# Three feed-forward weight loads issued earlier on GpSimd's queue, in an eight-core fused two-layer kernel

## The chip, the cores and the metric

The kernel runs on all eight cores of one Trainium2 chip, each with its own share of the rows. The metric is device time in microseconds (us) of the slowest core. Engines are named as in the profile: PE is TensorE's matmul, PEld its weight load, DVE VectorE, ACT ScalarE, POOL GpSimd, SP SyncE.

## The reference

Cut to what matters (layer norms are without weights, `jax.nn` functions shortened):

```python
h = tok_kernel(log_dt, Lambda, x)            # state-space mixer, (16, 128, 1024)
h = concatenate([h, txt], axis=1)            # + 77 text rows of 1024
h = h + layernorm(h) @ (w0 * blockmask0).T   # layer 0, projection, 1024 x 1024
xf = layernorm(h).astype(bfloat16)           # layer 0, feed-forward in int8 values
qg, sg = quant(xf * inv_gate); qu, su = quant(xf * inv_up)
gate, up = (qg @ w_gate.T) * sg * s_wgate, (qu @ w_up.T) * su * s_wup
inter = clip(silu(gate) * up, -10, 10)
qi, si = quant(inter * inv_inter)
h = h + (qi @ w_down.T) * si * s_wdown
h = h + layernorm(h) @ (w1 * blockmask1).T + bias   # layer 1, projection
h = h + nf4_ffn(layernorm(h))                # layer 1, 2752 hidden, 4-bit codes + low rank
```

A block mask is on where the sum of the integers of a 32 x 32 block is above zero.

## The kernel before

Each core has 410 rows (154 text rows, 256 token rows), in four tiles: tile 0 (128 text rows), tile 1 (26 text rows, `NARROW`), tiles 2 and 3 (token rows made by the mixer). `hs` holds them through all layers. `layers` does everything up to layer 1's projection (to about 184 us of the span), `nf4_forward` the last feed-forward.

The order of every engine's work in `layers` is written by hand: the table `PLACE` (L132) gives each kind of task a number per tile or chunk, and `in_places` (L768) runs an engine's tasks in the order of these numbers. An engine executes strictly in that order; semaphores only make it wait. The numbers of one kind mean nothing across engines except by these waits.

What the steps around the change are:

- **SP** (L797 to L831) issues nearly all loads on one queue, in order: masks and weights 0 to 7 of layer 0 in turn (L400, L407, 512 KB each), `ig` and `iu` (L801), masks 8 to 11 of layer 1, `sg`, `su`, `ii`, masks 12 to 15, then weights 8 to 15 of layer 1, each of which waits until the mask that lies in the same place has been summed.
- **ACT** sums each mask (`sum_mask`, L409; its instruction is L411) as it lands and spreads the sum (L418), between the work of the tiles: `take_rows` (L669) takes a token tile out of the mixer's PSUM, `normalise` (L1013) writes the normalised rows `xn`, `copy_rows` (L1029) copies the turned rows to `xnt`, `normalise_ffn` (L1036) writes `xb`. The summing of mask 8 stands at place 412, that of mask 9 at 458, the normalising of tile 2 at 479.
- **PE** turns `xn` (`turn_rows`, L1177), does the mixer's products (L687), the projection (L1244 for tile 0, L1235 for tile 1, L1248 for tiles 2 and 3), turns the quantised rows (L1202), and the gate and up products (L1273) and the down product (L1283). Tile 2's turning stands at place 492, behind the mixer's second half (452).
- **POOL** makes the inverse roots (L1103, L1106), the smoothing products (`smooth`, L1115, L1116), and masks off layer 1's weights (L443). It also issues the three feed-forward weight loads, `load_ffn` (L1092): gate, up and down weights, fp32 in HBM (16 KB a row of 128) and fp16 in SBUF (8 KB a row), on GpSimd's own queue. Ahead of them it waits for weight 6 of layer 0. The first gate product waits for `gate_loaded`, the up product for `up_loaded`, the first down product for `down_loaded`.

Of the kernel before, what the change touches and what calls it, by code (L numbers as in the profile page):

```python
# [84 lines left out]
def nf4_chain():  # L85
# [74 lines left out]
    "smooth": (510, 631, 787, 1034),  # L160
    "silu_table": (530,),
    "amax_and_scales": (541, 662, 819, 1066),
    "load_ffn": (553,),
    "to_integers": (573, 695, 851, 1098),
    "turn_quantised": (617, 739, 898, 1156),
    "copy_turned": (628, 754, 911, 1185),
# [1533 lines left out]
```

## Time and profile before

| what | us |
|---|---|
| median of 3 runs | 447.75 (447.38 to 513.93) |
| the profiled execution | 446.83 |
| its span (core 0, the slowest) | 445.0 |
| spans of the other cores | 440.0 to 442.0 |
| granted TensorE clock, mean, each core | 0.978 to 0.982 |
| PE busy | 409.5 (92%) |
| DVE / ACT / POOL busy | 333.9 / 293.0 / 183.7 |

Times in the rows count from the start of core 0's span where no other core is named. In a timeline a row is start, duration, engine, line, operation, out<-in, shape, count, and in brackets the idle time of the engine before it and what ended it. In the rows on DMAs the last number is the time from issue to landing; "packets" are what the 16 DMA engines moved one at a time.

### The profile page before, as it was taken

What the parts mean: (1) busy time and instruction counts of PE and PEld (TensorE: products, weight loads), DVE (VectorE), ACT (ScalarE), POOL (GpSimd) and SP (SyncE); (2) the same over time, 40 slices, a digit from 0 to 9 for tenths busy, and PEclk for the clock granted to TensorE, in tenths of its full rate; (3) what the DMA queues carried; (4) which work ended last, traced back from release to release, by engine and by line L of the source; (5) the groups of instructions that cost most, each with busy time, mean ns of one, the idle gap of its engine ahead of it and who ended that gap; (6) DMA issues with size and microseconds to landing.
All of it is one profiled execution on the core that took longest, in us unless ns stands there. A gap on an engine that the chain in (4) does not pass through costs nothing.

```text
span 445.0 us, 5029 instructions; the slowest of 8 cores (440.0 to 445.0 us)
## 1 busy us (share of the span) xinstructions
PE 409.5 (92%) x1748; PEld 221.5 (50%) x1748; DVE 333.9 (75%) x499; ACT 293.0 (66%) x360; POOL 183.7 (41%) x126
## 2 busy tenths in 40 slices
PE   1587789999988999979999999999999999999995
PEld 2445544444444545635555555555455555555552
DVE  7888755676886776799999899878999989940000
ACT  4796669662446434498999799779999896820000
POOL 1300155668674653223555446444645454450000
PEclk9869989999999999989999999999999999999999
DMA  7999949990043130299979999999999999200000
GB/s 180 331 326 333 301 94 173 239 357 11 0 132 152 47 96 1 75 240 233 211 191 233 183 187 189 199 211 219 212 221 208 214 232 227 73 20 14 6 19 20
DMA packets 23009, 73.55 MB, mean 165 GB/s; under 512 B 3613, under 2 KB 5149, under 8 KB 22599
## 3 DMA queue, kind: packets, MB, share of 16 engines
q1 hardware_dynamic: 22119, 69.67, 63.5%
q0 software_dynamic: 432, 3.15, 4.4%
q10 hardware_dynamic: 432, 0.41, 0.3%
q8 instruction: 14, 0.23, 0.3%
q14 instruction: 12, 0.10, 0.1%
HBM read 74.68 MB, written 1.68 MB: 172 GB/s over the span
## 4 chain that ended last, share of the span: by engine, by line
PE 79%; DVE 8%; ACT 4%; POOL 3%; issue 3%; DMA 2%; SPq 0%; DVEq 0%; POOLq 0%
PE acc L1566 27%; PE acc L1520 26%; PE ly_pO L1248 12%; PE ly_pO L1244 3%; DMA w_attn<-in_am 2%; PE ly_pO L1273 2%; PE ly_pO L687 2%; PE ly_pR L1177 1%; PE acc L1542 1%; PE ly_pO L1235 1%; DVE ly_st L865 1%; PE ly_pO L1283 1%; DVE nf_work L346 1%; PE acc L1532 1%; POOL ly_late L1129 1%
## 5 line engine op out<-in xcount | busy, mean ns | idle before, releaser
L332 ACT ACTIVATE nf_work<-nf_work,ident_offs 128x1024 f32<-128x1024 f32 (+1 forms) x129 | 130.1, 1061 | 15.0 <-DVE nf_work L346 13.8
L346 DVE SCALAR_TENSOR_TENSOR nf_work<-nf_codes,nf_work 128x1024 f32<-128x1024 int32 (+1 forms) x114 | 126.8, 1169 | 0.2 <-ACT nf_work L332 0.2
L1520 PE MATMUL acc<-w_gu,w_attn 128*128 128x410 f32 x240 | 86.9, 518 | 0.0
L1520 PEld LDWEIGHTS acc<-w_gu,w_attn 128*128 128x128 f32 x240 | 45.5, 193 | 37.0 <-issue 37.0
L1566 PE MATMUL acc<-nf_x,un_pool 128*128 128x410 f32 x176 | 61.5, 508 | 0.0
L1566 PE MATMUL acc<-nf_x,w_attn 128*128 128x410 f32 x176 | 61.0, 507 | 0.0
L367 POOL TENSOR_TENSOR w_attn<-w_attn,un_pool 128x1024 f32<-128x1024 f32 x16 | 38.7, 2418 | 52.5 <-DVE w_attn L346 52.5
L1248 PE MATMUL ly_pO<-w_attn,ly_xnt 128*128 128x512 f32 x128 | 56.6, 595 | 0.3 <-ACT ly_xnt L1029 0.3
L1566 PEld LDWEIGHTS acc<-nf_x,un_pool 128*128 128x128 f32 x176 | 33.2, 190 | 28.0 <-issue 27.3
L1566 PEld LDWEIGHTS acc<-nf_x,w_attn 128*128 128x128 f32 x176 | 33.4, 190 | 27.3 <-issue 27.3
L332 ACT ACTIVATE nf_work<-nf_codes,ident_offs 128x1024 f32<-128x1024 int32 (+1 forms) x38 | 41.6, 1095 | 1.2 <-DVE w_attn L346 0.4
L1482 DVE SCALAR_TENSOR_TENSOR nf_o<-acc,bd,hs 128x128 f32<-128x128 f32 (+2 forms) x24 | 7.2, 355 | 45.6 <-PE acc L1566 43.3
L1248 PEld LDWEIGHTS ly_pO<-w_attn,ly_xnt 128*128 128x128 f32 x128 | 23.8, 190 | 27.9 <-issue 27.7
L1103 POOL TENSOR_TENSOR ly_mv<-ly_mv,ly_mhalf 128x1 f32<-128x1 f32 x16 | 11.0, 686 | 60.5 <-DVE ly_mv L873 60.4
L1520 PE MATMUL acc<-w_gu,un_pool 128*128 128x410 f32 x96 | 34.0, 510 | 0.0
L1244 PE MATMUL ly_pO<-w_attn,ly_xnt 128*128 128x512 f32 x64 | 31.2, 639 | 0.0
L367 POOL TENSOR_TENSOR w_attn<-w_attn,nf_absmax 128x1024 f32<-128x1024 f32 x8 | 18.9, 2359 | 23.3 <-DVE w_attn L346 23.3
L367 POOL TENSOR_TENSOR un_pool<-un_pool 128x1024 f32<-128x1024 f32 x8 | 18.9, 2361 | 19.4 <-DVE un_pool L346 19.4
L346 DVE SCALAR_TENSOR_TENSOR w_attn<-nf_codes,nf_work 128x1024 f32<-128x1024 int32 (+1 forms) x20 | 23.3, 1164 | 4.1 <-ACT nf_work L332 4.1
L1520 PEld LDWEIGHTS acc<-w_gu,un_pool 128*128 128x128 f32 x96 | 17.9, 189 | 14.5 <-issue 14.5
L346 DVE SCALAR_TENSOR_TENSOR un_pool<-nf_codes,nf_work 128x1024 f32<-128x1024 int32 (+1 forms) x18 | 20.9, 1160 | 3.9 <-ACT nf_work L332 3.9
L865 DVE BATCH_NORM_STATS2 ly_st<-hs 128x6 f32<-128x512 f32 x30 | 19.2, 684 | 4.0 <-POOL hs L1133 3.3
(201 smaller groups left out, 557.1 us busy)
## 6 DMA issues: line engine op xcount, KB each, us to landing
nf_codes<-in_codes SPq DMA_DIRECT2D x30, 512.0 KB, 10.0
un_pool<-in_absmax SPq DMA_DIRECT2D x48, 256.0 KB, 8.7
w_attn<-in_am SPq DMA_DIRECT2D x16, 512.0 KB, 17.7
w_attn<-in_aw SPq DMA_DIRECT2D x16, 512.0 KB, 16.9
nf_absmax<-in_absmax SPq DMA_DIRECT2D x28, 256.0 KB, 9.9
w_attn<-in_codes SPq DMA_DIRECT2D x6, 512.0 KB, 8.4
nf_codes<-in_codes SPq DMA_DIRECT2D x8, 384.0 KB, 10.3
un_pool<-in_absmax SPq DMA_DIRECT2D x10, 192.0 KB, 10.0
```

The source lines that it names most:

```text
L332: nc.scalar.activation(work[:, 0:n], (codes if i == 0 else work)[:, 0:n], ACT.Prelu, scale=scale, bias=offs[:, i:i + 1], alpha=leak).then_ ...
L346: nc.vector.scalar_tensor_tensor(out=(slots[u % len(slots)] if last else work)[:, 0:n], in0=codes[:, 0:n], scalar=offset, in1=work[:, 0:n] ...
L367: nc.gpsimd.tensor_tensor(top, top, absmax[:, 0:n], ALU.mult).then_inc(unpacked, 1)
L687: last = nc.tensor.matmul(ps[half][2 * B * g:2 * B * (g + 1), a * NB:(a + 1) * NB], m1[:, h, a], e2[:, h], start=(r == 0), stop=(r == 1))
L865: last = v.bn_stats(sums[:, 6 * half:6 * half + 6], hs[:, t, HALF * half:HALF * (half + 1)])
L1103: G.tensor_tensor(mv[n][t][:, 3:4], mv[n][t][:, 2:3], mhalf[:], ALU.pow).then_inc(root_ready, 1)
L1244: last = mm(o[:, half], x[:, k], w[:, k, HALF * half:HALF * (half + 1)], start=(k == 0), stop=(k == KC - 1))
L1248: last = mm(o[:, half], x[:, k], w[:, k, HALF * half:HALF * (half + 1)], start=(k == 0), stop=(k == KC - 1))
L1273: last = mm(o[:, half], x[:, k], w[:, k], start=(k == 0), stop=(k == KC - 1))
L1482: add = lambda to, y, tokens: v.scalar_tensor_tensor(out=to, in0=y, scalar=bd[:, n:n + 1], in1=tokens, op0=ALU.add, op1=ALU.add)
L1520: last = mm(y, w[:, k * P:(k + 1) * P], xt[:, k], start=(k == 0 and (not odd or u == 1)), stop=(k == KC - 1 and odd))
L1566: last = mm(y, w[:, k * P:(k + 1) * P], x2[:, j], start=(j == 0), stop=(j == HJ - 1))
```

## The change

One number of `PLACE` changes: `load_ffn`, which was at 553, behind `smooth` of tile 0 (510), is at 300, behind the inverse root of tile 1 (177) and ahead of that of tile 2 (470).

```diff
     "silu_table": (530,),
     "amax_and_scales": (541, 662, 819, 1066),
-    "load_ffn": (553,),
+    "load_ffn": (300,),
     "to_integers": (573, 695, 851, 1098),
```

The function that it places is unchanged:

```python
pool.wait_ge(prep["w_loaded"][KC - 2], 16)
...
G.dma_start(rows(wg), io["wg"][:]).then_inc(gate_loaded, 16)
G.dma_start(rows(wu), io["wu"][:]).then_inc(up_loaded, 16)
G.dma_start(rows(wd[:]), io["wd"][:]).then_inc(down_loaded, 16)
```

GpSimd's instructions from the first inverse roots to the smoothing of the second tile, before (-) and now (+); `ly_mv_n` are the moments of four norms' tiles, L1103 and L1106 an inverse root, L1115 and L1116 the smoothing, L1096 to L1098 the three loads:

```order
 L1103 TENSOR_TENSOR ly_mv_1<-ly_mv_1,ly_mhalf 128x1
 L1106 TENSOR_TENSOR ly_mv_1<-ly_mv_1 128x1
+L1096 DMA w_gu<-in_wg 128x4096
+L1097 DMA w_gu<-in_wu 128x4096
+L1098 DMA ly_wd<-in_wd 128x4096
 L1103 TENSOR_TENSOR ly_mv_2<-ly_mv_2,ly_mhalf 128x1
 L1106 TENSOR_TENSOR ly_mv_2<-ly_mv_2 128x1
...
 L1115 TENSOR_TENSOR ly_xsg<-ly_xb,ly_ig 128x1024
 L1116 TENSOR_TENSOR ly_xsu<-ly_xb,ly_iu 128x1024
-L1096 DMA w_gu<-in_wg 128x4096
-L1097 DMA w_gu<-in_wu 128x4096
-L1098 DMA ly_wd<-in_wd 128x4096
 L1103 TENSOR_TENSOR ly_mv_1<-ly_mv_1,ly_mhalf 128x1
 L1106 TENSOR_TENSOR ly_mv_1<-ly_mv_1 128x1
```

The three loads, with the wait ahead of them, have moved past two inverse roots and the first smoothing. Nothing moves on PE, DVE, ACT or SP.

## Rows read from the trace of the kernel before

**Rows 1.** The page: busy time, share of the span and instructions of each engine.

```profile
PE 409.5 (92%) x1748; PEld 221.5 (50%) x1748; DVE 333.9 (75%) x499; ACT 293.0 (66%) x360; POOL 183.7 (41%) x126
```

**Rows 2.** The chain of waits, 53 to 60 us (start, us, what).

```profile
53.66 3.56 issue
...
57.87 1.90 PE ly_pR L1177 x8
```

**Rows 3.** GpSimd's timeline: its long wait and the first of the three loads.

```profile
51.79 0.55 POOL L1103 TENSOR_TENSOR ly_mv<-ly_mv,ly_mhalf 128x1 f32<-128x1 f32 x1 [33.10 <-DVE ly_mv L873]
...
59.89 0.75 POOL L1096 DMA_DIRECT2D w_gu<-in_wg  x1
```

**Rows 4.** The page: GpSimd's queue (packets, MB, share of 16 engines' span).

```profile
q0 software_dynamic: 432, 3.15, 4.4%
```

**Rows 5.** SP's queue: issue of weight 6, masks 8 to 11, layer 1's weights.

```profile
14.87 1.20 SPq L407 DMA_DIRECT2D w_attn<-in_aw  x1
...
22.32 6.82 SPq L400 DMA_DIRECT2D w_attn<-in_am  x4
...
47.35 28.84 SPq L407 DMA_DIRECT2D w_attn<-in_aw  x8
```

**Rows 6.** DMA issues to landing: weight 6 (window 14.9:16.0), mask 8 (22.35:23.35).

```profile
w_attn<-in_aw SPq DMA_DIRECT2D x1, 512.0 KB, 19.6
...
w_attn<-in_am SPq DMA_DIRECT2D x1, 512.0 KB, 19.5
```

**Rows 7.** Stretches: busy PE, PEld, DVE, ACT, POOL, then clock, DMA share, GB/s.

```profile
59.90:62.30 2.40, 2.40 (x40) 1.21 (x36) 1.62 (x4) 2.38 (x4) 1.81 (x4) 0.84 0.02 7
62.40:64.40 2.00, 2.00 (x30) 0.97 (x23) 0.51 (x2) 1.99 (x4) 0.00 (x0) 1.00 1.00 172
```

**Rows 8.** DMA in the window 36.6:41.8, SP's queue alone (packets, MB, share).

```profile
q1 hardware_dynamic: 488, 1.78, 102.6%
```

**Rows 9.** DMA in the window 66:78, both queues at once (packets, MB, share).

```profile
q0 software_dynamic: 212, 1.53, 83.1%
q1 hardware_dynamic: 134, 0.51, 16.9%
```

**Rows 10.** ScalarE's timeline, 45 to 66 us.

```profile
46.12 1.05 ACT L411 ACTIVATE w_attn<-w_attn 128x1024 f32<-128x1024 int32 x1
...
48.74 0.32 ACT L418 ACTIVATE un_pool<-un_pool 128x32 f32<-128x32 f32 x1 [1.48 <-DVE un_pool L636]
49.67 1.02 ACT L1029 ACTIVATE ly_xnt<-ly_pR 128x1024 f32<-128x1024 f32 x1 [0.61 <-PE ly_pR L1177]
...
52.64 1.24 ACT L1013 ACTIVATE ly_xn<-hs,ly_mv 128x1024 f32<-128x1024 f32 x1 [0.91 <-POOL ly_mv L1106]
54.33 1.24 ACT L1036 ACTIVATE ly_xb<-hs,ly_mv 128x1024 bf16<-128x1024 f32 x1 [0.45 <-POOL ly_mv L1106]
...
65.45 1.13 ACT L1040 ACTIVATE ly_xsg<-ly_xsg,ly_iv 128x1024 f32<-128x1024 f32 x1
```

**Rows 11.** Core 3: mask 8's landing, and PE's turning of tile 2.

```profile
21.56 6.93 SPq L400 DMA_DIRECT2D w_attn<-in_am  x4
...
w_attn<-in_am SPq DMA_DIRECT2D x1, 512.0 KB, 19.3
...
54.42 1.97 PE L1177 MATMUL ly_pR<-ident_offs,ly_xn 128*128 128x128 f32 x8
```

**Rows 12.** VectorE's timeline, at 36 and at 61.5 us.

```profile
36.20 1.22 DVE L679 TENSOR_TENSOR un_pool<-un_pool 128x1024 f32<-128x1024 f32 x1
...
61.51 0.17 DVE L927 RECIPROCAL ly_iv<-ly_sc 128x2 f32<-128x2 f32 x1
```

**Rows 13.** PE's timeline: tile 0's up product, the next tile's gate product.

```profile
80.68 1.89 PE L1273 MATMUL ly_pO<-w_gu,ly_quT 128*128 128x512 f16 x8
...
85.44 1.89 PE L1273 MATMUL ly_pO<-w_gu,ly_qgT 128*128 128x512 f16 x8 [1.09 <-DVE ly_quT L935]
```

**Rows 14.** The page: the load of the up weights, issue to landing.

```profile
w_gu<-in_wu POOLq DMA_DIRECT2D x1, 1024.0 KB, 18.5
```

## The prediction

> **What bounds the kernel now.** I read the page first: PE is busy 92% of the span, so what makes PE wait or slow costs time nearly one for one [rows 1]. Next the chain of waits around the change: it runs through PE, with one hole of 3.56 us at 53.66, in the mixer's second half, which the profile puts down to nothing ("issue"); from 57.87 PE turns tile 2 and is then dense [rows 2]. Last the queues: which load lands when, and who would wait for it. The three loads are issued at 59.89 [rows 3], where the DMA engines had nothing to do (share 0.02) [rows 7]: the gap between the masks, which were all issued early, and layer 1's weights.
>
> **What the change does.** It removes and adds no instruction. It moves three issues and a wait for weight 6 to a place where POOL is idle: before 51.79 it waits 33.10 us for VectorE, from 18.7 on [rows 3]. Weight 6 is issued at 14.87 and lands 19.6 us later, at 34.5 [rows 5, 6]. So the issues happen at 34.5 instead of 59.9, 25 us earlier. Behind the wait on POOL stands only the inverse root of tile 2, due at 51.8, so the wait itself costs nothing; the issues (0.75 us the first [rows 3]) leave a place that is not in the chain: worth 0.
>
> **What the loads' readers gain: nothing.** The tightest is the up load: issued 0.75 behind the first, it lands 18.5 us later, at about 79.1, and is read at 80.68, without a wait (no bracket in the row) [rows 13, 14]. Earlier weights have no one who waits for them.
>
> **What the loads cost the others.** The queue of GpSimd moved its 432 packets in 4.4% of sixteen engines' span [rows 4]: 0.044 x 445 = 19.6 us of all 16 DMA engines, 27 packets per engine. In the old place it began in an empty stretch. In the new place the engines are full with SP's queue: from 36.6 to 41.8 their share is 1.03 [rows 8], and every load in flight there is pushed back by what the new packets take.
>
> How the two queues share an engine is seen where both had work, 66 to 78: 212 packets of GpSimd's to 134 of SP's [rows 9], so at least one of q0 for each of q1. A q0 packet takes 0.831 x 12 x 16 / 212 = 0.75 us, a q1 packet there 0.242 us; alone, at 36.6 to 41.8, a q1 packet takes 1.026 x 5.2 x 16 / 488 = 0.175 us.
>
> When does q0 start? After its issue at 59.89 the engines stood still until about 62.3 (share 0.02) and were full from 62.4 [rows 7]: 2.5 us. So it starts at 34.5 + 2.5 = 37.0.
>
> The load that matters is **mask 8**, the first of layer 1. It is issued at 22.32 and lands 19.5 us later, at 41.8 [rows 5, 6]. Between 37.0 and 41.8 SP's queue moves 4.8 / 0.175 = 27 packets per engine, and at one for one these let all 27 q0 packets pass. So mask 8 lands 19.6 us later at the least, and 27 x (0.242 - 0.175) = 1.8 us more at the most, if mixed packets are slower: 61.4 to 63.2, I take 62.3.
>
> ACT, in its fixed order, sums mask 8 at 46.12 [rows 10], right behind `take_rows`, and everything behind waits with it. From the landing on ACT needs, back to back: two sums of 1.05 and their read-out, a spread of 0.32, a copy of turned rows (0.93 from its start to the next one's) and the normalising of tile 2, 1.24 [rows 10]: 4.6 us, neighbours overlapping by 0.1. Mask 9 lands before its sum's turn, as the next 512 KB of the queue. So PE starts to turn tile 2 at 62.3 + 4.6 = 66.9 instead of 57.87 (its first row begins at 57.80): **+9.1 us**. Of 20.5 us of delay 11.4 are absorbed, by mask 8's own slack (41.8 to 46.1, 4.3 us), by ACT's waits up to `xn` (1.48, 0.61 and 0.91) and by the hole of PE (3.56), which now lies in PE's waiting.
>
> What follows. PE is dense from there, and its work depends on ACT and DVE, whose work moves by the same 9.1. One thing moves more: `xb` starts at 54.33, 3.5 us ahead of PE's turning, and will start with it, so the scales of tile 0, ready at 61.7 [rows 12], come 12.5 later instead of 9.1. ACT takes them up at 65.45 [rows 10], 3.8 us after they are ready, which covers the 3.4 just so. The masks behind mask 9 come one every 1.6 us (512 KB at 330 GB/s), far ahead of ACT's need for them. Layer 1's weights, once slowed by q0, find it empty; nobody waited for them, so that is 0. The clock: PE restarts after 12 us of idling at half clock (1.2 GHz), as it did after the hole (0.84 in the stretch 59.9 to 62.3 [rows 7]). That loss is in the old time too; I put the difference at 0, with 0 to +2 as bounds (a few us more at half speed).
>
> The other cores: core 3's mask 8 lands at 21.56 + 19.3 = 40.9, and it turned tile 2 at 54.42 [rows 11]. There the delay is 40.9 + 20.5 + 4.6 - 54.4 = 11.6, and its end 441.8 + 11.6 = 453.4, against 445.0 + 9.1 = 454.1 on core 0. So the slowest stays about where core 0 puts it.
>
> **Sum.** 446.83 + 9.1 = 455.9 for an execution like the profiled one. That one lies 0.9 below the median of 447.75, so I expect a median of 456.8: slower by 2.02%, on the very edge of what a measurement of this kernel can tell from no change (2%, 9 us). The term's own bounds: 8.2 without the slower packets, 12 with all of them and 2 us of clock; as medians, 455.9 to 459.8.
>
> **Rivals.**
>
> 1. *The loads start late and mask 8 gets past them (no change).* Place: the three issues at 34.5. Mask 8 can be 11.4 us late for free, that is 15 q0 packets per engine; so if q0 starts after 41.8 - 15 x 0.175 = 39.2 instead of 37.0, nothing is lost: 447.8. Partly late gives 0 to 9 us. For it: the 2.5 us from issue to first packet are one sample. Against: POOL is free, and in the old place the engines had no break between the three loads. The Trainium skill (SBUF — State Buffer, Who interferes with whom) has a rule for it: a VectorE copy or tensor_scalar in its two-port mode keeps GpSimd from writing descriptors until it ends, a tensor_tensor does not. VectorE is in a tensor_tensor at 36.2 to 37.4 [rows 12], so by that rule the start isn't held up; no run so far shows it either way.
>
> 2. *SP's queue has the better share when it is deep.* If q1 got two packets for each of q0, 13 or 14 q0 packets (10.4 us) would be ahead of mask 8: inside its 11.4 us of slack, so 448. Against: SP issued eight of layer 1's weights from 47 to 76 [rows 5], so its queue had work at 66 to 78, and the share was 1.6 to 1 the other way [rows 9].
>
> 3. *More than the mask.* The instruction stream comes through the same engines: the hole of 3.56 us on PE is such an unexplained stop, and behind 0.75 us packets each such stop gets longer; with the clock at half for longer, after 12 us of idling, one or two more stops of that size add 3 to 6 us: 460 to 463. Against: ACT and DVE show none in this stretch.
>
> 4. *Faster.* It needs someone who waited for q0's traffic at 60 to 87. The next gap of PE behind the first gate and up products is 1.09 us, ended by VectorE and not by a DMA [rows 13]; all of it would give 446.7.
>
> **Chances.** The sum as worked out 0.58 (0.35 above the 2% line, 0.23 below it, since it lies on it), rival 1 0.14, rival 2 0.06, rival 3 0.17, rival 4 0.05. Slower by over 2%: 0.35 + 0.17 = 0.52; within 2%: 0.23 + 0.14 + 0.06 = 0.43; faster 0.05. The range of 8 in 10 takes in rivals 1 and 2 and the near part of rival 3: 447.7 to 461; left out are rival 4 and half of rival 3. The likeliest case's own range is 455.9 to 459.8.
>
> **What the profile of the changed kernel would show.** Right: L1096 issues at about 34.5, GpSimd's queue at work from 37 to about 62, mask 8 lands at 61 to 63; ACT has one wait of 15 us or more, ended by the DMA of `in_am`, ahead of L411; PE waits for it at L1177 until 66 to 67; the DMA share is low behind 80 us; from tile 2's turning to the end all is as before. Wrong: mask 8 lands before 53 (rivals 1 and 2), or ACT's wait is shorter than 12 us, or the time from tile 2's turning to the end (387.2 us now) changes by over 1 us (rivals 3 and 4).

## The result, and the profile after

The changed kernel took 451.39 us (median of 8 runs; 450.24 the fastest), the kernel before 448.94 (8 runs): ratio 1.0071, 95% interval 1.0036 to 1.0106. That is slower by 0.7%, about 3.2 us, beyond doubt but inside what counts as no change at 2%. The prediction said 456.8, +9.1 us. In some executions a part of the cores, or all, have a granted clock below 0.93 instead of 0.96 or more, and the time is 470 us and more: the ratios leave these executions out, except those of e13 and e15 (0.9977 and 1.0008), which had no others and are not used here, and "the mean core" below is the mean span of the cores at 0.96 or more, over all executions of a kernel on one chip.

The spans of the profiled execution, core by core:

```profile
core 0: 448.1 us, clock 0.972
core 1: 446.5 us, clock 0.973
core 2: 444.4 us, clock 0.974
core 3: 447.9 us, clock 0.971
core 4: 447.3 us, clock 0.976
core 5: 443.7 us, clock 0.978
core 6: 448.5 us, clock 0.972
core 7: 445.5 us, clock 0.975
```

Before, they were 440.0 to 442.0 on seven cores and 445.0 on core 0. So core 0, from which the prediction was read, lost 3.1 us, and the seven others lost 1.7 to 7.3: the slowest core is now core 6, which was at 441.2. The page of core 6, against [rows 1, 4]:

```profile
PE 410.5 (92%) x1748; PEld 222.1 (50%) x1748; DVE 333.4 (74%) x499; ACT 293.2 (65%) x360; POOL 183.9 (41%) x126
...
q0 software_dynamic: 432, 3.15, 4.2%
...
PE 74%; DMA 10%; DVE 6%; ACT 4%; POOL 3%; issue 2%; SPq 0%; DVEq 0%; POOLq 0%; ACTq 0%
```

The work is the same; DMA is 10% of the chain that ended last, against 2% in core 0's page of the kernel before, and most of it is one load of a mask. GpSimd's timeline on core 6, against [rows 3]:

```profile
33.99 0.75 POOL L1096 DMA_DIRECT2D w_gu<-in_wg  x1 [14.95 <-DMA w_attn<-in_aw]
```

The first issue stands where it was expected, behind weight 6; the two others follow at 34.73 and 35.26. Then the DMA engines of core 6, in windows 35:38, 38:40 and 40:50 (packets, MB, share of 16 engines), each group of lines one window, against [rows 8, 9]:

```profile
q1 hardware_dynamic: 278, 1.00, 101.7%
...
q0 software_dynamic: 27, 0.22, 62.9%
q1 hardware_dynamic: 78, 0.30, 52.0%
...
q0 software_dynamic: 171, 1.27, 77.6%
q1 hardware_dynamic: 175, 0.62, 23.1%
```

To 38 there is not one packet of GpSimd's queue, 4 us after the issue (the first is at 38.24); from there on the two queues take turns, 171 packets to 175. ScalarE's timeline on core 6, against [rows 10]:

```profile
51.35 1.06 ACT L411 ACTIVATE w_attn<-w_attn 128x1024 f32<-128x1024 int32 x1 [7.28 <-DMA w_attn<-in_am]
...
58.49 1.06 ACT L411 ACTIVATE w_attn<-w_attn 128x1024 f32<-128x1024 int32 x1 [4.67 <-DMA w_attn<-in_am]
59.46 0.19 ACT L411 ACTIVATION_READ_ACCUMULATOR w_attn<-w_attn 128x1 f32 x1
59.55 1.22 ACT L1013 ACTIVATE ly_xn<-hs,ly_mv 128x1024 f32<-128x1024 f32 x1
```

Not one wait of 15 us but two, 7.28 for mask 8 and 4.67 for mask 9, which the prediction had "before its sum's turn". The chain of waits of core 6, 30 to 75 us (start, us, what), against [rows 2], names mask 9:

```profile
22.99 35.48 DMA w_attn<-in_am
...
59.64 1.14 ACT ly_xn L1013
60.78 0.14 issue
60.92 1.94 PE ly_pR L1177 x8
62.86 4.67 PE ly_pO L1235 x64
```

PE's timeline has the same hole, on core 0 and then on core 6:

```profile
61.00 1.94 PE L1177 MATMUL ly_pR<-ident_offs,ly_xn 128*128 128x128 f32 x8 [3.87 <-ACT ly_xn L1013]
```

```profile
60.92 1.94 PE L1177 MATMUL ly_pR<-ident_offs,ly_xn 128*128 128x128 f32 x8 [6.26 <-ACT ly_xn L1013]
62.79 4.74 PE L1235 MATMUL ly_pO<-w_attn,ly_xnt 128*32 128x256 f32 x64
...
82.68 1.89 PE L1273 MATMUL ly_pO<-w_gu,ly_qgT 128*128 128x512 f16 x8
84.41 1.89 PE L1273 MATMUL ly_pO<-w_gu,ly_quT 128*128 128x512 f16 x8
```

Core 0 turns tile 2 3.2 us later than before, and from there to its end takes 448.1 - 61.0 = 387.1 us, as before (387.2). Core 6 turned it at 53.44 before, 7.5 us earlier than now. Its rows of the kernel before show a thing that core 0's didn't have:

```profile
53.44 1.09 PE L1177 MATMUL ly_pR<-ident_offs,ly_xn 128*128 128x128 f32 x8
54.46 3.66 PE L1235 MATMUL ly_pO<-w_attn,ly_xnt 128*32 128x256 f32 x64
...
73.27 1.89 PE L1273 MATMUL ly_pO<-w_gu,ly_qgT 128*128 128x512 f16 x8
78.03 1.90 PE L1273 MATMUL ly_pO<-w_gu,ly_quT 128*128 128x512 f16 x8 [2.87 <-DMA w_gu<-in_wu]
```

In the kernel before, core 6 waited 2.87 us for the up weights. With the loads issued early, no core waits for them. Core 6's account, from these rows: tile 2's turning comes 7.5 later; up to the gate product 1.9 more are lost (21.76 against 19.83 us), since turning and narrow projection take 1.94 + 4.74 instead of 1.09 + 3.66; gate product to up product gives back 3.0 (1.73 against 4.76); the rest is 0.9 longer (364.1 against 363.2). Sum +7.3, the difference of the spans. The 1.9 is the clock; from the end of the narrow projection to the gate product core 6 takes 15.15 us both times. The stretches (busy PE, PEld, DVE, ACT, POOL, granted clock, DMA share, GB/s) of before, then after:

```profile
53.40:58.00 4.60, 4.60 (x75) 2.84 (x72) 1.22 (x1) 3.67 (x5) 4.20 (x2) 1.00 0.38 142
```

```profile
60.90:67.40 6.50, 6.48 (x72) 3.81 (x72) 2.28 (x2) 5.48 (x7) 4.25 (x2) 0.68 0.98 304
```

The same 72 matmuls ran at 2.4 GHz before, where PE had idled 1.35 us, and partly at 1.2 GHz now, behind 2.73 and 6.26 us of idling with 0.42 us of work between them.

The slowest core and the mean core don't tell the same. The mean core took 447.5 us here (44 spans). On the one chip where the changed kernel ran again next to the kernel before (e14), it took 446.4 us (36 spans) against 442.3 (90 spans), and the two of its executions with all cores at 0.96 or more took 450.29 and 452.69. So a core loses 4 us or more on average, and the time of the slowest 3.2: in many executions of the kernel before one or two cores lie well behind the others, at 446 to 449 beside 440 to 442, and set the time there.

### The profile page after: what moved, and what is told of

It is laid out like the page before. It is cut to its first block, busy times and chain, and to the rows that moved or that the text cites. A ratio compares the mean times of both kernels' runs of the same rounds, so it can differ in the third digit from the quotient of the medians.

```text
span 448.5 us, 5029 instructions; the slowest of 8 cores (443.7 to 448.5 us)
## 1 busy us (share of the span) xinstructions
PE 410.5 (92%) x1748; PEld 222.1 (50%) x1748; DVE 333.4 (74%) x499; ACT 293.2 (65%) x360; POOL 183.9 (41%) x126
## 4 chain that ended last, share of the span: by engine, by line
PE 74%; DMA 10%; DVE 6%; ACT 4%; POOL 3%; issue 2%; SPq 0%; DVEq 0%; POOLq 0%; ACTq 0%
PE acc L1566 27%; PE acc L1520 26%; PE ly_pO L1248 12%; DMA w_attn<-in_am 10%; PE ly_pO L1273 2%; PE ly_pR L1177 1%; PE acc L1542 1%; PE ly_pO L1235 1%; DVE ly_st L865 1%; PE ly_pO L1283 1%; DVE nf_work L346 1%; ACT w_attn L411 1%; PE acc L1532 1%; POOL ly_late L1129 1%; ACT ly_xn L1013 1%
## 5 line engine op out<-in xcount | busy, mean ns | idle before, releaser
L332 ACT ACTIVATE nf_work<-nf_work,ident_offs 128x1024 f32<-128x1024 f32 (+1 forms) x129 | 130.1, 1061 | 12.6 <-DVE nf_work L346 11.4
L1566 PE MATMUL acc<-nf_x,un_pool 128*128 128x410 f32 x176 | 61.5, 508 | 0.0
L1566 PEld LDWEIGHTS acc<-nf_x,un_pool 128*128 128x128 f32 x176 | 33.2, 190 | 28.0 <-issue 27.3
L1103 POOL TENSOR_TENSOR ly_mv<-ly_mv,ly_mhalf 128x1 f32<-128x1 f32 x16 | 11.0, 688 | 41.0 <-DVE ly_mv L873 41.0
L411 ACT ACTIVATE w_attn<-w_attn 128x1024 f32<-128x1024 int32 x16 | 16.8, 1048 | 13.0 <-DMA w_attn<-in_am 13.0
```

What stands on the lines that cost most here:

```text
L332: nc.scalar.activation(work[:, 0:n], (codes if i == 0 else work)[:, 0:n], ACT.Prelu, scale=scale, bias=offs[:, i:i + 1], alpha=leak).then_ ...
L411: nc.scalar.activation(masks[k].bitcast(F32), masks[k], ACT.Copy, accum_out=sums[:, k:k + 1]).then_inc(summed, 1)
L1103: G.tensor_tensor(mv[n][t][:, 3:4], mv[n][t][:, 2:3], mhalf[:], ALU.pow).then_inc(root_ready, 1)
L1566: last = mm(y, w[:, k * P:(k + 1) * P], x2[:, j], start=(j == 0), stop=(j == HJ - 1))
```

## The experiments

Edits are against the changed kernel, unless it is said that they are against the kernel before. Ratios are to the kernel before, with 95% intervals. e1 to e15 are the runs' labels; "the gain" and "the loss" are the two sides of the change, the wait for the up weights that it removes and the late masks.

**When GpSimd's packets begin (e2, e5).** The loads wait for weight 5, or for weight 7, instead of weight 6.

```diff
-                pool.wait_ge(prep["w_loaded"][KC - 2], 16)
+                pool.wait_ge(prep["w_loaded"][KC - 3], 16)   # e2; KC - 1 in e5
```

> The changed kernel, but the three early loads wait for weight 5 of layer 0 and not for weight 6, so they start 3 to 4 us earlier. Theory A: then all 27 packets per engine are ahead of mask 8, which lands 20 us late, at 61 to 63, mask 9 1.5 us behind it, PE turns tile 2 at 65 to 67 and the time rises to 455 to 458 (ratio 1.018 to 1.022), which is what the prediction had for the change itself. If the start of the queue is not what decides (rival: the queues share otherwise when SP's is deep): about as the change, 1.007.

> The changed kernel, but the three early loads wait for weight 7 of layer 0, 2.6 us later than weight 6. Theory A: GpSimd's queue starts at 41 on most cores, just ahead of mask 8's undisturbed landing; mask 8 lands 0 to 4 us late and mask 9 9 to 11 us late, at 51 to 54, so PE turns tile 2 at 54 to 57 as in the kernel before: ratio 0.998 to 1.003. Rival (what costs is the overlap of the queues as such, wherever it falls): 1.005 to 1.008, as the change.

With weight 5: 453.74 us, ratio 1.0132 (1.0095 to 1.0169). With weight 7: 0.9963 (0.9913 to 1.0013). ScalarE and PE on core 0 with weight 5:

```profile
59.21 1.06 ACT L411 ACTIVATE w_attn<-w_attn 128x1024 f32<-128x1024 int32 x1 [15.44 <-DMA w_attn<-in_am]
...
61.59 1.04 ACT L411 ACTIVATE w_attn<-w_attn 128x1024 f32<-128x1024 int32 x1
...
64.00 1.94 PE L1177 MATMUL ly_pR<-ident_offs,ly_xn 128*128 128x128 f32 x8 [8.70 <-ACT ly_xn L1013]
```

And with weight 7:

```profile
49.32 1.05 ACT L411 ACTIVATE w_attn<-w_attn 128x1024 f32<-128x1024 int32 x1
...
51.25 1.24 ACT L1013 ACTIVATE ly_xn<-hs,ly_mv 128x1024 f32<-128x1024 f32 x1 [0.79 <-POOL ly_mv L1106]
...
62.94 1.06 ACT L411 ACTIVATE w_attn<-w_attn 128x1024 f32<-128x1024 int32 x1 [2.70 <-DMA w_attn<-in_am]
```

The first is the picture that was predicted for weight 6: one wait of 15 us, mask 9 in time behind it, 64.00 - 59.21 = 4.8 us from the landing to the turning (4.6 predicted). There the issue stands at 29.0, early enough for all of the 432 packets (431 from 33.2 on to 59 by the DMA view) to pass ahead of mask 8. With weight 7, whose issue is at 35.3, masks 8 and 9 are in time and only a later mask is waited for. Some 6 us of start time lie between +1.3% and -0.4%: the start decides. Neither expectation was met in full. With weight 5 the time fell some 2 us short of what was expected. With weight 7 the queue started at 38.3 to 40.0 over the cores and not at 41, yet mask 9 landed at 43.0 to 46.5 and not at 51 to 54, and the ratio lies below the expected range.

**What delays the start (e7).** SP issues `ig`, `iu` and all behind them only when weight 7 has landed, so that little of SP's work is left in the DMA engines when GpSimd issues (a stop of SP's queue, for this measurement alone).

```diff
+            sp.wait_ge(prep["w_loaded"][KC - 1], 16)
```

> The changed kernel, with SP waiting for weight 7 of layer 0 before it issues ig, iu and the masks of layer 1. So when GpSimd issues its loads, SP's queue holds only mask 7 and weight 7. It is a look at one thing: the time from the issue on GpSimd to its queue's first packet, 1.4 to 2.5 us where the engines were empty (before) and 3.9 to 4.4 us where they were full (after). If the descriptors already in the engines are what the new queue waits behind: about 2 to 3 us, since the rest of SP's queue is shorter than 2.6 us. If it is GpSimd (15 us idle, or VectorE's work at that time): still 4 us or more. The total is of no interest; it will be longer, since the masks come late.

One execution, 456.13 us. The issue on core 0, then its DMA engines in the windows 30:32.3 and 32.3:33.3:

```profile
30.96 0.75 POOL L1097 DMA_DIRECT2D w_gu<-in_wg  x1 [12.99 <-DMA w_attn<-in_aw]
...
q1 hardware_dynamic: 157, 0.55, 63.4%
...
q0 software_dynamic: 14, 0.11, 124.0%
q1 hardware_dynamic: 9, 0.02, 6.1%
```

The first packet comes 1.4 us after the issue here, and 1.4 to 2.8 on all eight cores, against 3.9 to 4.4 on all cores of the changed kernel. The traces of the other runs sort the same way. Where 11 or 12 of SP's loads were issued and had not landed when GpSimd issued (the changed kernel, e1 to e3, e5, e6, e8, e11, e14, e15), the lag was 3.9 to 4.9 us on every core. Where there were none to four (the kernel before, e4, e7, e9, e10, e12, e13), it was 1.4 to 3.3 us. What counts is how much of SP's queue is outstanding, not how busy the engines are: on core 6 of e9, issue at 51.55, their share was 1.01 and the lag 2.03 (columns as in [rows 7]):

```profile
51.50:53.50 2.00, 0.00 (x0) 0.00 (x0) 0.00 (x0) 1.24 (x1) 1.95 (x5) 1.00 1.01 287
```

Nor is it VectorE. On core 2 of e3 it stood idle from 32.55 to 34.58, with the issue at 32.80, and the first packet still came at 37.32, 4.5 us behind the issue; on core 2 of the kernel before it was busy for nine tenths of the lag, which was 1.45. The rows of core 2 of e3:

```profile
32.80 0.75 POOL L1096 DMA_DIRECT2D w_gu<-in_wg  x1 [14.49 <-DMA w_attn<-in_aw]
34.58 1.23 DVE L435 SCALAR_TENSOR_TENSOR w_attn<-acc,w_attn 128x1024 f32<-128x1024 f32 x1 [2.03 <-PE acc L424]
```

**Which loads cost (e1, e6).** The gate load alone, or the gate and up loads, go early; the others stay in the old place.

```diff
-    "load_ffn": (300,),
+    "load_ffn": (300, 553),
...
+                for dst, src, loaded in (loads[:1] if t == 0 else loads[1:]):   # e1; [:2], [2:] in e6
```

> The changed kernel with only the gate load early; the up and down loads stay behind the first smoothing. Theory A (each GpSimd packet that gets into the queue ahead of mask 9 pushes it back; the start of tile 2 waits for mask 9): 9 packets per engine instead of 27 are early, so mask 9 lands about 7 us late, at 50, before ACT has a use for it; PE turns tile 2 at about 57.8 on core 0 and the time is that of the kernel before, ratio 1.000 +- 0.003. Rival B (the early place itself costs, by the wait or by the issue on GpSimd): still 1.005 or more. Rival C (any early traffic costs, by slower instruction loads or the clock): a third of the loss, about 1.002.

> The changed kernel with the gate and up loads early and the down load behind the first smoothing. Theory A: 18 packets per engine are early and all but none of them are through before mask 9, which then lands 14 us late at 56 to 58, a microsecond or two earlier than in the changed kernel; PE turns tile 2 at 58 to 60: ratio 1.002 to 1.006. Rival (a cost per load or per byte, linear): two thirds of the loss, 1.005; no loss from one load alone (seen) and full loss from three would then be out of line.

Gate alone: 445.67 us, 0.9963 (0.9936 to 0.9991), the one version whose interval lies wholly below 1, and just below the range that was expected. Gate and up: 0.9968 (0.9928 to 1.0008), where 1.002 to 1.006 was expected. On core 0 of e6, ScalarE waits for both masks, 4.40 and 1.79 us:

```profile
50.28 1.06 ACT L411 ACTIVATE w_attn<-w_attn 128x1024 f32<-128x1024 int32 x1 [4.40 <-DMA w_attn<-in_am]
...
54.54 1.06 ACT L411 ACTIVATE w_attn<-w_attn 128x1024 f32<-128x1024 int32 x1 [1.79 <-DMA w_attn<-in_am]
```

Still tile 2's turning is at 54.8 to 57.2 over the cores, against 57.3 to 61.2 with all three. The mean core took 441.3 us with the gate load alone (442.5 before on that chip), 442.8 with two loads (442.4 before), and some 4 us more than before with all three. So the cost isn't in proportion to the packets: the last third costs most, since the delay is paid only behind the slack. And the missed expectation had left out the other side, PE's wait for the up weights, which an early up load removes. e6 with the wait for weight 7 (e8) gave 1.0001 (0.9943 to 1.0058), and its mean core took 442.1 us (442.0 before): the 0.993 to 0.997 that was expected didn't come.

> The gate and up loads early behind weight 7 of layer 0 instead of weight 6, the down load behind the first smoothing. Theory A with the second part that the runs so far suggest (what the early loads gain is PE's wait for the up weights, which in the kernel before falls on most cores in some executions): mask 9 lands at 46 or a little before, no wait of consequence on ACT, up weights there by 58; ratio 0.993 to 0.997. If the gain is not from the up load: 1.000.

**ScalarE's fixed order.** The sums of masks 8 and 9 go behind tile 2's normalising (places 499 and 500), in the changed kernel (e3) and, as a control, in the kernel before (e4).

```diff
-    "sum_mask": (99, 143, 172, 197, 231, 273, 313, 340, 412, 458, 544, ...
+    "sum_mask": (99, 143, 172, 197, 231, 273, 313, 340, 499, 500, 544, ...
-    "spread_sum": (156, 158, 195, 210, 244, 286, 326, 352, 439, 527, ...
+    "spread_sum": (156, 158, 195, 210, 244, 286, 326, 352, 501, 527, ...
```

> The changed kernel, with the sums of masks 8 and 9 and the spreading of mask 8's sum moved on ACT behind the normalising for the feed-forward of tile 0, into its idle stretch. The early loads stay. Theory A: mask 9 still lands at 57 to 59, but nothing of tile 2 waits behind it; PE turns tile 2 when its own code is there (54 to 58) and the time is that of the kernel before, ratio 0.998 to 1.002. Rival C (contention slows PE's instruction loads or the clock by itself): the loss stays, 1.004 or more.

> Control for the run before it: the kernel before with the same move of the sums on ACT. Theory A: ACT had idle time in either place, so 0.998 to 1.002; if the run before it gains by the move itself and not by the escape from the mask, this one gains too (below 0.997).

e3: 1.0001 (0.9970 to 1.0032); e4: 1.0004 (0.9969 to 1.0040). The same move is worth nothing without the early loads and takes the 0.7% away with them. In the mean core e3 still lies 0.9 us above the kernel before (443.4 against 442.5), and e4 doesn't (442.4). Tile 2's turning is back at 53.1 to 56.7; on core 0 PE then waits one step later, again through mask 9:

```profile
54.63 1.09 PE L1177 MATMUL ly_pR<-ident_offs,ly_xn 128*128 128x128 f32 x8
...
58.83 1.06 ACT L411 ACTIVATE w_attn<-w_attn 128x1024 f32<-128x1024 int32 x1 [3.51 <-DMA w_attn<-in_am]
...
62.07 8.83 PE L1248 MATMUL ly_pO<-w_attn,ly_xnt 128*128 128x512 f32 x16 [2.75 <-ACT hs L669]
```

With mask 9's sum moved on to place 520 (e11) there was no ratio; the profiled execution took 449.2 us and the mean core 443.5 against 442.0 before, so this is no better than e3. ScalarE then waits for later masks, up to 2.5 us.

> The changed kernel with mask 8's sum behind the feed-forward normalising (as in the sums-late run) and mask 9's sum still further back, behind the copy of tile 2's turned rows and the second take_rows. In the sums-late run PE still waited up to 2.8 us ahead of L1248 for the copy that stood behind mask 9's sum. Theory A: now nothing of tile 2 waits for a mask; PE starts L1248 right behind L1235, mask 9's sum costs ACT 1 us where it is dense: ratio 0.996 to 1.000. If it stays at 1.000 to 1.003, the rest of the loss is elsewhere.

**The other side: who waits for the up weights.** Against the kernel before, with the loads ahead of the first smoothing (place 490, some 6 us earlier) or behind the second tile's inverse root (place 625):

```diff
-    "load_ffn": (553,),
+    "load_ffn": (490,),   # e9, e12, e13; 625 in e10
```

> The kernel before with the three loads at place 490, ahead of the first smoothing and not behind it: issued at 52 to 54, about 5 us earlier, long after masks 8 and 9 have landed. It isolates the gain. If PE's wait for the up weights is the gain: up weights land by 74, no core waits for them, ratio 0.994 to 0.998. If the early place gains in another way, this has no part of it: 1.000.

> The kernel before with the three loads at place 625, behind the second tile's inverse root: issued at 64 to 68, 8 us later. If the margin of the up weights in the kernel before is 1.5 us or less, PE waits 6 to 9 us ahead of L1273's second half or its first on every core, and the ratio is 1.012 to 1.020. If the up load has room (as the prediction took it from core 0's row): below 1.005.

Place 490 (e9): 0.9969 (0.9928 to 1.0010); the mean core took 440.9 us against 442.0 before. Its issue is past masks 8 and 9, and PE waits for the up weights on no core; the profiled spans are 438.0 to 442.5. Place 625 (e10) gave one time to be compared, 454.71, and no ratio; its mean core took 449.5 us. Its PE waits for the up load 3.9 to 7.1 us on every core, and on four cores also for the gate load, up to 3.7; on core 1:

```profile
78.26 1.89 PE L1273 MATMUL ly_pO<-w_gu,ly_qgT 128*128 128x512 f16 x8 [0.74 <-DMA w_gu<-in_wg]
87.25 3.59 PE L1273 MATMUL ly_pO<-w_gu,ly_quT 128*128 128x512 f16 x8 [7.10 <-DMA w_gu<-in_wu]
```

The profile of e4, whose loads stand where they stood before, has that wait on six cores; on core 2:

```profile
82.13 3.42 PE L1273 MATMUL ly_pO<-w_gu,ly_quT 128*128 128x512 f16 x8 [3.78 <-DMA w_gu<-in_wu]
```

So in the kernel before the wait is there in one execution and on one core, and not on the next. Four more runs, on another chip, repeated place 490 (e12, e13), the change (e14) and weight 7 (e15):

> The same kernel as in the place-490 run, whose interval still held 1. If its gain is PE's wait for the up weights, which costs the kernel before about 0 to 4 us in one execution and nothing in another: ratio 0.994 to 0.998 again, with times that lie closer together than those of the kernel before. If that ratio was chance: 1.000.

> Place 490, the gain alone: ratio 0.994 to 0.998 against before. If the gain is not real: 1.000.

> The changed kernel on the same chip: gain and loss together, ratio 1.004 to 1.010.

> The wait on weight 7 on the same chip: the gain without the loss, within 0.002 of place 490 and 0.008 to 0.013 below the changed kernel. If the loss were not from the start of the queue, it would lie with the changed kernel.

None of the four gave a ratio to be used, so the mean core is what is left, and it resolves more than the ratios did:

| on this chip | mean core, us | spans |
|---|---|---|
| before, beside e12 | 442.3 | 56 |
| before, beside e13 to e15 | 442.3 | 90 |
| place 490, e12 | 440.9 | 28 |
| place 490, e13 | 441.2 | 52 |
| weight 7, e15 | 442.0 | 40 |
| weight 6, the change, e14 | 446.4 | 36 |

The mean of one execution's cores scatters by about 1 us from execution to execution, so by an estimate from this scatter each row is good to 0.2 to 0.4 us. Place 490 gains 1.1 to 1.4 us here and 1.1 in e9, three times the same way; the change loses 4.1 against the kernel before and 5.2 against place 490, which has the gain and not the loss. Weight 7 keeps 0.3 us of the gain (0.5 in e5); it lies 0.8 above place 490 and 4.4, or 1.0%, below the change, as was expected for e15.

## Why the prediction was wrong

*The issue, and POOL's wait at no cost*: right (33.99 on core 6, and nobody waited for GpSimd).

*"What the loads' readers gain: nothing"*: failed. It was read from core 0 alone, the latest core at that point, whose up load landed 1.6 us ahead of its use. Core 6 waited 2.87 us for it. Rival 4 asked the right question and looked for the answer on the same core. In the versions that lose the wait without delaying mask 9 much (e1, e9, e12, e13), that is worth 1.1 to 1.4 us of the mean core, and 0.3 to 0.4% by the ratios of e1 and e9.

*One q0 packet for each of q1*: right, 171 to 175 (q0 is GpSimd's queue, q1 SP's). The Trainium skill (DMA: Bandwidth & Descriptors, Issuing engines are not separate DMA queues) has it that loads issued by different engines run on the same 16 DMA engines and interleave there. The trace agrees, with these counts.

*"2.5 us. So it starts at 37.0"*: this step made the error of size. The sample was taken where the engines stood still; behind a full queue it took 3.9 to 4.4 us, and packets began at 38.2 on core 6 and 39.1 on core 0. Mask 8 then had 12 to 14 q0 packets per engine in front of it and not 27, and landed at 51 instead of 62.3. Rival 1, "partly late", is what happened. The cause that it weighed and argued away, VectorE holding up GpSimd, isn't it: the lag goes with SP's outstanding loads and not with VectorE. Its threshold failed, since it looked at mask 8 alone: from a start at 39.2 on nothing was to be lost, but core 0 started at 39.1 and lost 3.2 us, through mask 9. And the start isn't the whole miss: in e2, where all packets do pass ahead of mask 8, the time rose by 1.3% and not by the 2.0% of the sum. There core 0's mask 8 landed 37.7 us behind its issue, 18.2 more than before (19.6 to 21.4 predicted), and the gain was left out.

*"Mask 9 lands before its sum's turn"*: failed, and for the same reason. When all q0 packets pass ahead of mask 8, mask 9 follows within 2 us, as e2 shows. When half of them do, mask 9's own packets each have one of GpSimd's ahead of them too: between the landings of masks 8 and 9 on core 6 the engines took 132 packets of q0 and 131 of q1, 7.2 us, and the rest stood ahead of mask 10. So it is mask 9 that sets tile 2's turning.

*Landing to turning 4.6 us, the slack absorbs the first part*: right in kind; 4.8 in e2 and, from mask 9's landing, 60.92 - 58.49 = 2.4 in the changed kernel, since only one sum and the normalising are left. The absorbing slack of 11.4 us was that of core 0 with its hole of 3.56 us (the parts that are listed add up to 10.9). The other cores turned tile 2 3.3 to 4.4 us earlier before, and so lost up to 7.5 us where core 0 lost 3.2. Core 3 was looked at, but only to see that it would not be the slowest.

*The clock, "the difference at 0, with 0 to +2 as bounds"*: right for core 0, which had half clock before as well (turning and narrow projection took 6.0 us before and 6.2 now). On core 6 it is 1.9 us, since it was the one core that had done these two at full clock before, in 4.7 us against 6.0 to 7.0 on the others.

*"387.2 us from turning to end"*: held on core 0 (387.1); on core 6, 387.8 became 387.6, but as the sum of a loss of 2.8 and a gain of 3.0.

Net, in the mean core: a loss of 5.2 us (the change against place 490) less a gain of 1.1 (place 490 against the kernel before), which is the 4.1 measured. That the loss is the wait for the masks is shown by e2, e3 and e5, which change nothing but when the loads start or where the sums stand. It stays open why moving both sums leaves 0.9 us and not a gain like that of e9; the wait through mask 9 in e3's rows speaks for the same loss in a smaller size.

## What to carry to other kernels

An early load is not free because its issuer is idle: count which loads of the other queue are still to land, give the newcomer one packet for each of theirs from its true start, and look at every one of these loads, since the one that is hit in the middle of the burst may not be the one that sets the time. Take the slack, and who waits, from all cores and not from the slowest. Here the loads are best issued some 6 us earlier than before (place 490) or with the gate weights alone early, each worth 0.3 to 0.4% by its ratio and some 1.1 us of the mean core, and not behind weight 6 all together.

## What the runs showed of the hardware

A DMA that GpSimd issued had its first packet 1.4 to 3.3 us later when none to four of SP's loads were outstanding, and 3.9 to 4.9 us later behind 11 or 12 of them, on every core of every trace, with the DMA engines full or not and VectorE idle or not. From then on the two queues took turns, 171 packets to 175 in 10 us; since a packet of GpSimd's took 0.73 us and one of SP's 0.21, GpSimd's queue had 77.6% of the engines' time. A core's TensorE that idled 2.73 and 6.26 us instead of 1.35 ran the next 72 matmuls with a mean clock of 0.68 for 6.5 us instead of 1.00, and lost 1.9 us.
